# DeepFM on one core: tile 14 fetched line by line, left-over terms made by GpSimd, and the last field transposed without its squares

## The chip, the cores and the metric

The kernel runs on one core of a Trainium2 chip (trn2). The metric is the device time of one execution in microseconds (us). Before the change it is 145.49 us, the median of three runs (145.2 to 145.5).

## The reference, cut to what matters

```python
B, F, V, E = (2048, 26, 12500, 16)      # D1, D2 = 64, 32
linear_term = fm_bias + lin_w[f_ix, idx].sum(axis=1)
e = fm_emb[f_ix, idx]
s = e.sum(axis=1)
fm_out = linear_term + 0.5 * ((s * s).sum(axis=-1) - (e * e).sum(axis=(1, 2)))
d = dnn_emb[f_ix, idx].reshape(B, F * E)
h = relu(d @ W1 + b1)
h = relu(h @ W2 + b2)
dnn_out = (h @ W3 + b3)[:, 0]
return sigmoid((stack([fm_out, dnn_out], axis=1) @ Wf + bf)[:, 0])
```

The three tables lie together as lines of 33 numbers (16 for the network, 16 for the factorization machine, 1 linear), 26 x 12,500 of them. An index beyond the table counts as its last line. In 22 of the fields nearly every index does so, and in four (the "direct" fields) most don't.

## The kernel before, in words

2048 samples are 16 tiles of 128, in 8 halves of two tiles. **Direct fields** (4): the line of every sample is fetched. GpSimd does it, one gather of 128 lines for one tile and field (line 434). For tile 14, three of its four fields are fetched instead one line at a time, by SyncE (288 lines) and ScalarE (96), each with a DMA whose address is a number in a register (lines 369 to 377). A register load (line 373) takes 32 of the numbers from SBUF; they got there by three DMAs into `single_at` (line 394). **The other 22 fields**: the few indices that don't fall on the last line of their table are sorted into 45 columns of 128 entries by VectorE and TensorE (0 to 52 us), and GpSimd gathers each column into `pool`. What finds no place in a column is "left over"; `left_i` counts it. With the inputs at hand the count is 0, and the branch for it is never taken.

The work is a fixed list of 37 units. Units 0 to 3 are direct ones (tiles 0 to 7), 16, 23 and 30 too (tiles 8 to 13), 34 is tile 14, 35 the first three direct fields of tile 15, 36 its last field ("field"). The others are "visits": two pairs of a column and a half. For each unit VectorE prepares the operands (`spread_fields`, `match_samples`, `sum_direct`), ScalarE copies the network part of direct lines (`put`, line 1079), TensorE transposes (`turn`, lines 932, 936, 944), ScalarE copies the result to SBUF (`keep`, line 1093), and TensorE multiplies by W1 and adds up in PSUM (`first`, lines 971, 979, 987). When a half is complete, ScalarE and VectorE finish it: `end_first` (ReLU, line 1098), `end_fm` (lines 857 and 860), `second` (line 1001), `end_second` (line 1104), `third` (the logit, line 1009) and `end_third` (sigmoid, line 1112). Tiles 14 and 15 are finished one by one.

Every engine runs its own list in order, and semaphores tie them together. TensorE does `turn(k)`, `first(k - 1)`, then `second` and `third` of finished halves; ScalarE does `put(k)`, `keep(k)` and the `end_` steps. GpSimd's list is: direct gathers of tiles 0 to 7, columns 0 to 19, tiles 8 and 9, columns 20 to 29, tiles 10 and 11, columns 30 to 39, tiles 12 and 13, columns 40 to 44, field 3 of tile 14, and tile 15.

After unit 11 VectorE reads `left_i` into a register and branches over `add_left`, which would make the left-over terms with GpSimd's gathers. Then `left_ready` is raised. TensorE adds `left_wide` (zero here) to each half, two matmuls at line 957: for halves 0 to 3 when they close, for 4 to 7 when they open. In unit 36, VectorE's `square_field` writes the sum of squares of the last field behind its line, and the transpose takes both (34 rows). At line 1015 `stay_busy` makes matmuls whose result nobody reads.

Of the kernel before, what the change touches and what calls it, by code (L numbers as in the profile page):

```python
# [17 lines left out]
def deepfm_kernel(nc, r_idx, rows_dram, fm_bias, W1, b1, W2, b2, W3, b3, Wf, bf, out, V, DIRECT):  # L18
# [39 lines left out]
    FIRST = 2  # L58
    assert V < KEY and CELLS * KEY < 1 << 24 and TILES % (2 * HT) == 0 and HT * P <= 256
# [11 lines left out]
    LOWS = sorted({low(c, h) for c, h in VISITS})  # L71
    assert all(GSTEP * (h // 2) <= c < GSTEP * (h // 2) + GCOLS for c, h in VISITS)
# [58 lines left out]
    LEFT_AT = 11  # L131
    LATE = 4
    FINAL = []
    for h in range(NH - 1):
        FINAL += [max([CLOSES[h]] + [k + 2 for k in FINAL[-1:]] + [LEFT_AT + 1])]
# [6 lines left out]
    BEYOND = len(PARTS) - 3  # L142
    assert FINAL[BEYOND] == NEAR - 1 and all(k + 3 < NEAR for k in FINAL[:BEYOND])
    assert all(UNITS[k][0] == "visits" for k in range(NEAR, NEAR + 3))
    assert all(FINAL[h] < OPENS[h + 4] for h in range(NH - 4)) and OPENS[LATE] > LEFT_AT + 1
    AHEAD = 4

    with ExitStack() as ctx:
# [104 lines left out]
        last_field = sb("last_field", [P, ROW + 1])  # L253
        last_field_squares = sb("last_field_squares", [P, E])
        w1_field = sb("w1_field", [ROW + 1, WIDE])
# [6 lines left out]
        left_place = sb("left_place", [P, NG, CELLS], U32)  # L262
        left_col = sb("left_col", [P, NG, CELLS], U32)
        left_a = sb("left_a", [P, NG, CELLS])
        left_b = sb("left_b", [P, NG, CELLS])
        left_c = sb("left_c", [P, NG, CELLS])
        left_low = sb("left_low", [P, NG, CELLS])
# [31 lines left out]
        h2_ps, logit_ps = end_bank[0:D2, 0:SPAN], end_bank[:, SPAN:SPAN + TILES]  # L299

# [45 lines left out]
        left_added = sem("left_added")  # L346
# [21 lines left out]
        def fetch_singles(engine, start, stop):  # L368
            numbers = [engine.alloc_register(f"number{b}") for b in range(BATCH)]
            for j, (t, i) in enumerate(SINGLES):  # L370
                engine.wait_ge(single_made[j], 16)
                for first in range(start, stop, BATCH):
                    engine.load(numbers, single_at[:, j * P + first:j * P + first + BATCH])
                    for b in range(BATCH):
                        byte = bass.RuntimeValue.of_register_unchecked(numbers[b], min_val=0, max_val=4 * F * V * ROW)
                        engine.dma_start(direct[first + b:first + b + 1, t, i, :].bitcast(U8),
                                         row_bytes[:, bass.ds(byte, 4 * ROW)]).then_inc(single_landed[j], 16)
# [10 lines left out]
        def _(sp):  # L388
# [13 lines left out]
            sp.dma_start(w1_field[E:ROW + 1, D1:WIDE], ident[0:TERMS, 0:TERMS]).then_inc(w1_field_loaded, 16)  # L402
            fetch_singles(sp, 0, P - BY_ACT)
# [6 lines left out]
        def _(gp):  # L410
# [26 lines left out]

            for kind, n, i in FETCHES:
                if kind == "direct":
                    if i == 0 and n in (0, HT):  # L440
                        gp.wait_ge(direct_made, 1 if n < HT else 2)
                    if (n, i) == (TILES - 1, DIRECT - 1):
                        fetch(last_field[:, 0:ROW], direct_row[:, n, i:i + 1], last_field_landed)
                    else:
                        fetch(direct[:, n, i, :], direct_row[:, n, i:i + 1], direct_landed[n])
# [7 lines left out]
            with gp.If(left > 0):  # L453
# [4 lines left out]
                gp.wait_ge(left_rows_made, 1)  # L458
                for f in range(S):
                    if f:  # L460
                        gp.wait_ge(left_added, f)
                    gp.dma_start(left_w1[:], W1[f * E:(f + 1) * E, :].unsqueeze(0).broadcast_to([P, E, D1])
                                 ).then_inc(left_w1_loaded, 16)
                    for t in range(TILES):
                        fetch(left_in[:, t, :], left_row[:, t // HT, f, t % HT:t % HT + 1], left_landed)

        @block.vector
        def _(dve):
# [8 lines left out]

            left_steps = [0]

            def left_step(ins):  # L480
                ins.then_inc(left_stepped, 1)
                left_steps[0] += 1

            def left_settle():
                dve.wait_ge(left_stepped, left_steps[0])
# [21 lines left out]

            def over_halves(table):
                return table[:].rearrange("p f q -> p (f q)").unsqueeze(1).broadcast_to([P, NH, HCELLS])

            def by_half(t):
                return t[:].rearrange("p g (d k) -> p (g d) k", d=2)
# [207 lines left out]
            def add_left():  # L720
                left_step(nc.vector.tensor_scalar(left_place[:], places[:], float(P - 1), None, ALU.add))
                left_settle()
                dve.wait_ge(left_tables_made, 2)
                left_step(nc.vector.tensor_scalar(left_col[:], left_place[:], 7, None, ALU.logical_shift_right))
                left_step(nc.vector.tensor_scalar(left_c[:], half_no[:], -PACE / 4, float(-1 - 4 * FIRST), ALU.mult,
                                                  ALU.add))
                left_settle()
# [145 lines left out]
            for k in range(NEAR):  # L873
# [25 lines left out]
        def _(pe):  # L899
# [61 lines left out]
            def first(k):  # L961
# [30 lines left out]
                if k in FINAL[:LATE]:  # L992
                    last = add_left(FINAL.index(k), True)
# [184 lines left out]
```

## Time and profile before

| | |
|---|---|
| time, median of 3 runs | 145.49 us |
| the profiled execution | 145.13 us |
| its span, first to last instruction | 143.4 us |
| TensorE busy | 83.1 us (58%) |
| VectorE busy | 113.3 us (79%) |
| ScalarE busy | 35.1 us (24%) |
| GpSimd busy | 102.3 us (71%) |
| mean granted TensorE clock | 0.988 |
| DMA | 2.82 MB, mean 20 GB/s |

How to read it: the busy shares are averages over a first part, in which the columns are sorted (TensorE nearly idle up to 57 us), a middle in which VectorE, ScalarE and TensorE work on units while GpSimd gathers, and an end in which the last tiles are finished step by step. An engine's busy share says nothing of what its neighbour waits for; the chain of work that ended last and the timelines do. DMA issues and register loads don't count as busy, so SyncE and much of ScalarE's work show only in the timelines. The granted clock is 1 at TensorE's 2.4 GHz level and 0.5 at its 1.2 GHz level.

### The profile page before, as it was taken

What the parts mean: (1) busy time and instruction counts of PE and PEld (TensorE: products, weight loads), DVE (VectorE), ACT (ScalarE), POOL (GpSimd) and SP (SyncE); (2) the same over time, 40 slices, a digit from 0 to 9 for tenths busy, and PEclk for the clock granted to TensorE, in tenths of its full rate; (3) what the DMA queues carried; (4) which work ended last, traced back from release to release, by engine and by line L of the source; (5) the groups of instructions that cost most, each with busy time, mean ns of one, the idle gap of its engine ahead of it and who ended that gap; (6) DMA issues with size and microseconds to landing.
All of it is one profiled execution on the core that took longest, in us unless ns stands there. A gap on an engine that the chain in (4) does not pass through costs nothing.

```text
span 143.4 us, 2582 instructions
## 1 busy us (share of the span) xinstructions
PE 83.1 (58%) x454; PEld 57.0 (40%) x454; DVE 113.3 (79%) x422; ACT 35.1 (24%) x76; POOL 102.3 (71%) x120
## 2 busy tenths in 40 slices
PE   0020000002303200899998499899997999979992
PEld 0000000002202200577775366666755676656541
DVE  3799999999999999999995687679794978356340
ACT  3300300000000000323333024434444334423541
POOL 5777777777777777777777777777777777777700
PEclk9999999999999999999999969999999999999999
DMA  3143211111111111111111111111111111111100
GB/s 85 9 68 62 41 15 19 17 15 15 10 15 15 19 19 15 17 13 12 15 17 17 17 15 14 17 12 17 14 15 15 21 14 12 17 19 14 14 9 2
DMA packets 8113, 2.82 MB, mean 20 GB/s; under 512 B 6247, under 2 KB 8071, under 8 KB 8093
## 3 DMA queue, kind: packets, MB, share of 16 engines
q0 software_dynamic: 3392, 1.80, 11.6%
q10 hardware_dynamic: 2928, 0.44, 1.7%
q1 hardware_dynamic: 1773, 0.38, 1.4%
q14 instruction: 16, 0.13, 0.3%
q8 instruction: 4, 0.07, 0.2%
HBM read 2.60 MB, written 0.01 MB: 18 GB/s over the span
## 4 chain that ended last, share of the span: by engine, by line
POOL 62%; issue 21%; PE 8%; DMA 3%; ACT 2%; DVE 1%; POOLq 0%; DVEq 0%
POOL direct L434 36%; POOL pool L434 26%; PE sums L987 2%; DMA direct<-in_rows,direct_row 2%; PE xt L944 2%; DMA idx_first<-in_r_idx 1%; PE sums L971 1%; PE end_bank L1009 1%; PE xt L932 1%; PE end_bank L1001 1%; ACT h L1098 1%; ACT ends L1104 1%; ACT x L1093 0%; PE tables L1015 0%; POOLq L452 0%
## 5 line engine op out<-in xcount | busy, mean ns | idle before, releaser
L434 POOL DMA_INDIRECT direct<-in_rows,direct_row x60 | 57.0, 949 | 19.0 <-issue 18.0
L434 POOL DMA_INDIRECT pool<-in_rows,pool_row x45 | 42.5, 943 | 13.7 <-issue 13.7
L944 PE MATMUL xt<-to_sample,pool 128*114 128x256 f32 x106 | 29.4, 402 | 2.6 <-DVE pool L826 2.6
L987 PE MATMUL sums<-x,w_win 114*82 114x256 f32 x106 | 28.7, 389 | 0.1
L1093 ACT COPY x<-xt 114x512 f32<-114x512 f32 (+3 forms) x37 | 19.1, 520 | 39.0 <-PE xt L944 27.6
L805 DVE TENSOR_SCALAR to_sample<-tables,sample 128x256 f32<-128x256 f32 x53 | 25.1, 474 | 0.0
L944 PEld LDWEIGHTS xt<-to_sample,pool 128*114 128x114 f32 x106 | 18.3, 185 | 10.2 <-issue 6.3
L987 PEld LDWEIGHTS sums<-x,w_win 114*82 114x82 f32 x106 | 16.0, 155 | 6.3 <-ACT x L1093 0.6
L820 DVE TENSOR_TENSOR pool<-tables,pool 128x192 f32<-128x192 f32 (+1 forms) x27 | 9.4, 350 | 5.6 <-issue 2.8
L659 DVE TENSOR_TENSOR to_slot<-slot_i,tables 128x3072 bf16<-128x3072 uint32 x4 | 13.4, 3345 | 0.0
L857 DVE TENSOR_SCALAR fm_line<-sums,fm_scale,fm_shift 18x256 f32<-18x256 f32 (+1 forms) x9 | 4.6, 511 | 11.0 <-PE sums L957 4.2
L932 PE MATMUL xt<-ident,direct_wide 128*114 128x128 f32 x32 | 7.5, 367 | 9.5 <-DVE direct_wide L842 7.4
L1079 ACT COPY direct_wide<-direct 128x128 f32<-128x128 f32 (+2 forms) x9 | 2.6, 288 | 38.3 <-issue 38.3
L803 DVE TENSOR_SCALAR tables<-tables,got_field 128x6 f32<-128x6 f32 x53 | 11.8, 222 | 0.0
L909 PE MATMUL sums<-ones,left_over 128*1 128x1 f32 x2 | 0.2, 164 | 18.0 <-DVE left_over L650 18.0
L932 PEld LDWEIGHTS xt<-ident,direct_wide 128*114 128x114 f32 x32 | 5.7, 240 | 12.3 <-issue 9.8
L909 PEld LDWEIGHTS sums<-ones,left_over 128*1 128x1 f32 x2 | 0.1, 80 | 18.7 <-DVE left_over L650 18.7
L914 PE MATMUL xt<-moved,to_slot 128*128 128x48 bf16 x48 | 2.3, 215 | 8.6 <-DVE moved L663 8.6
L971 PE MATMUL sums<-x,w_direct 114*82 114x256 f32 (+1 forms) x18 | 6.5, 447 | 0.0
L826 DVE TENSOR_REDUCE pool<-squares 128x2 f32<-128x32 f32 (+1 forms) x27 | 5.1, 188 | 0.9
L1104 ACT ACTIVATE ends<-end_bank,b2c 32x256 f32<-32x256 f32 (+1 forms) x9 | 4.0, 441 | 7.2 <-PE end_bank L1001 7.2
L914 PEld LDWEIGHTS xt<-moved,to_slot 128*128 128x128 bf16 x48 | 2.0, 118 | 8.8 <-DVE moved L663 8.8
(150 smaller groups left out, 114.4 us busy)
## 6 DMA issues: line engine op xcount, KB each, us to landing
direct<-in_rows SPq DMA_DIRECT2D x288, 0.1 KB
direct<-in_rows ACTq DMA_DIRECT2D x96, 0.1 KB
direct<-in_rows,direct_row POOLq DMA_INDIRECT x60, 2.5
pool<-in_rows,pool_row POOLq DMA_INDIRECT x45, 2.5
w_win<-in_W ACTq DMA_DIRECT2D x17, 24.0 KB
idx<-in_r_idx SPq DMA_DIRECT2D x1, 208.0 KB, 2.7
w_rows<-in_W SPq DMA_DIRECT2D x1, 88.0 KB
single_at<-single_byte SPq DMA_DIRECT2D x3, 0.5 KB, 3.6
```

The source lines that it names most:

```text
L434: nc.gpsimd.indirect_dma_start(out=rows, out_offset=None, in_=rows_dram, in_offset=bass.IndirectOffsetOnAxis(ap=numbers, axis=0)).then_inc ...
L659: nc.vector.tensor_tensor(to_slot[:, mine, :], slot_i[:, mine].unsqueeze(2).broadcast_to([P, SLOTS, P]), sample_no[:, 0:P].unsqueeze(1).br ...
L803: step(nc.vector.tensor_scalar(field_is[m % AHEAD][:, j, :], sample_no[:, 0:WIN], float(low(c, h)), got_field[:, c:c + 1], ALU.add, ALU.is ...
L805: ins = nc.vector.tensor_scalar(to_sample[:, m % AHEAD, j, :], sample_no, float(SPAN * h), sample[:, c:c + 1], ALU.add, ALU.is_equal)
L820: nc.vector.tensor_tensor(pool[:, slots, X_SPREAD].rearrange("p c (w e) -> p c w e", e=E), field_is[m % AHEAD][:, 0:n, :].unsqueeze(3).bro ...
L826: nc.vector.tensor_reduce(pool[:, slots, X_SQ], squares[m % 2][:, 0:n], AX.X, ALU.add).then_inc(squares_made, 1)
L932: last = nc.tensor.matmul(xt[k % 2][0:D_ROWS, j * P:(j + 1) * P], lhsT=direct_wide[:, t + j, :], rhs=ident[:], start=True, stop=True)
L944: last = nc.tensor.matmul(xt[k % 2][0:X_ROWS, j * SPAN:(j + 1) * SPAN], lhsT=pool[:, v, TURN], rhs=to_sample[:, m % AHEAD, j, :], start=Tr ...
L971: last = nc.tensor.matmul(sums(h, all_rows, t, tiles), lhsT=w1_direct[:], rhs=x[k % 2][0:D_ROWS, 0:tiles * P], start=k == OPENS[h], stop=h ...
L987: last = nc.tensor.matmul(sums(h, all_rows, HT * h, HT), lhsT=w1_win[:, LOWS.index(low(c, h)), :], rhs=x[k % 2][0:X_ROWS, j * SPAN:(j + 1) ...
L1093: nc.scalar.copy(x[k % 2][0:rows, 0:width], xt[k % 2][0:rows, 0:width]).then_inc(x_kept, 1)
L1104: nc.scalar.activation(ends[0:D2, t * P:(t + n) * P], h2_ps[:, 0:n * P], ACT.Relu, bias=b2c[:, 0:1]).then_inc(h2_kept, 1)
```

## The change

All four fields of tile 14 are now fetched line by line: 512 lines, of which SyncE issues 300 (90 of them ahead of its new branch), ScalarE 112 ahead of the units and 100 between the units 2 to 29. The registers are loaded in batches of 30, 28 and 25. GpSimd's gather of field 3 of tile 14 goes. The 17 DMAs that fill `w1_win` become one. The left-over terms are made by GpSimd, in its branch; the count is read by SyncE, which raises `left_ready`; VectorE has no branch any more. TensorE adds `left_wide` when a half opens, for all eight. The last field's squares are no longer in the transposed operand: VectorE multiplies them by a scale, and TensorE adds them by a matmul of one column straight into the logit of tile 15, which lies in another PSUM bank. At the end, the transpose of tile 15 comes ahead of the logit of tile 14, two filling matmuls there go and one more is replaced by the squares' matmul.

The diff, cut to its core:

```diff
-    SINGLES = [(SINGLE_TILE, i) for i in range(3)]
+    SINGLES = [(SINGLE_TILE, i) for i in range(DIRECT)]
...
-    BATCH = 32
-    BY_ACT = 32
+    BY_SP, SP_AHEAD, SP_BATCH = 300, 90, 30
+    ACT_FIRST, ACT_BATCH = 112, 28
+    PER_UNIT, UNIT_BATCH = 4, 25
+    BETWEEN = len(SINGLES) * P - BY_SP - ACT_FIRST
+    BATCH_UNITS = 1 + UNIT_BATCH // PER_UNIT
...
+    BETWEEN_FROM = 2
+    BETWEEN_TO = BETWEEN_FROM + BATCH_UNITS * (BETWEEN // UNIT_BATCH)
...
+        last_logit = xt[N % 2][:, 0:1]
...
+        def fetch_singles(engine, start, stop, numbers):
+            for first in range(start, stop, len(numbers)):
+                load_bytes(engine, numbers, first)
+                for b, number in enumerate(numbers):
+                    fetch_single(engine, number, first + b)
...
-            fetch_singles(sp, 0, P - BY_ACT)
+            numbers = [sp.alloc_register(f"number{b}") for b in range(SP_BATCH)]
+            fetch_singles(sp, 0, SP_AHEAD, numbers)
+
+            sp.wait_ge(left_zeroed, 1)
+            sp.wait_ge(left_known, 1)
+            left = sp.value_load(left_i[0:1, 0:1], min_val=0, max_val=B * S)
+            with sp.If(left > 0):
+                sp.wait_ge(left_filled, 1)
+            sp.sem_inc(left_ready, 1)
+            fetch_singles(sp, SP_AHEAD, BY_SP, numbers)
...
-                if k == LEFT_AT:
-                    dve.wait_ge(left_zeroed, 1)
-                    left = dve.value_load(left_i[0:1, 0:1], min_val=0, max_val=B * S)
-                    with dve.If(left > 0):
-                        add_left()
-                    dve.sem_inc(left_ready, 1)
...
-                    pe.wait_ge(last_field_squared, 1)
-                    last = nc.tensor.matmul(xt[k % 2][0:ROW + 1, 0:P], lhsT=last_field[:], rhs=ident[:],
+                    pe.wait_ge(last_field_landed, 16)
+                    last = nc.tensor.matmul(xt[k % 2][0:ROW, 0:P], lhsT=last_field[:], rhs=ident[:],
...
-                        if opening and h >= LATE:
-                            last = add_left(h, False)
-                if k in FINAL[:LATE]:
-                    last = add_left(FINAL.index(k), True)
+                        if opening:
+                            last = add_left(h)
...
+            def add_square():
+                pe.wait_ge(x_kept, N - 1)
+                pe.wait_ge(last_field_squared, 1)
+                nc.tensor.matmul(last_logit, lhsT=ident[:], rhs=last_field_square[:], start=True,
+                                 stop=False)
...
             second(len(PARTS) - 2)
             stay_busy(1)
+            turn(N - 2)
             third(len(PARTS) - 2)
-            stay_busy(2)
-            turn(N - 2)
             turn(N - 1)
             first(N - 2)
             first(N - 1)
-            stay_busy(1)
+            add_square()
             second(len(PARTS) - 1)
...
-            for i, f in enumerate(LOWS):
-                act.dma_start(w1_win[TERMS:X_ROWS, i, 0:D1], W1[f * E:(f + WIN) * E, :]).then_inc(w1_loaded, 16)
+            windows = bass.AP(W1.tensor, W1.offset, [[D1, WIN * E], [E * D1, len(LOWS)], [1, D1]])
+            act.dma_start(w1_win[TERMS:X_ROWS, :, 0:D1], windows).then_inc(w1_loaded, 16)
...
+            def fetch_between(k):
+                batch, n = divmod(k - BETWEEN_FROM, BATCH_UNITS)
+                at = BY_SP + ACT_FIRST + batch * UNIT_BATCH
+                if n == 0:
+                    load_bytes(act, numbers[:UNIT_BATCH], at)
+                else:
+                    for b in range(PER_UNIT * (n - 1), UNIT_BATCH if n == BATCH_UNITS - 1 else PER_UNIT * n):
+                        fetch_single(act, numbers[b], at + b)
+
             for k in range(NEAR):
                 put(k)
                 keep(k)
+                if BETWEEN_FROM <= k < BETWEEN_TO:
+                    fetch_between(k)
...
             put(N - 2)
+            keep(N - 2)
             end_third(len(PARTS) - 2)
-            keep(N - 2)
             keep(N - 1)
```

## Rows read from the trace of the kernel before

**Rows 1.** The page: chain by engine, and GpSimd's gathers of the costliest groups.

```profile
POOL 62%; issue 21%; PE 8%; DMA 3%; ACT 2%; DVE 1%; POOLq 0%; DVEq 0%
...
L434 POOL DMA_INDIRECT direct<-in_rows,direct_row x60 | 57.0, 949 | 19.0 <-issue 18.0
L434 POOL DMA_INDIRECT pool<-in_rows,pool_row x45 | 42.5, 943 | 13.7 <-issue 13.7
```

**Rows 2.** The chain that ended last, from 118 us: start us, us, what.

```profile
122.69 2.64 DMA direct<-in_rows,direct_row
...
135.34 0.38 PE sums L971 x2
...
137.11 0.35 PE end_bank L1009 x2
...
138.21 0.34 PE xt L936 x2
...
139.02 0.39 PE sums L979 x2
```

**Rows 3.** VectorE's timeline, 120 us to the end: start us, us, engine, line.

```profile
132.67 0.26 DVE L837 TENSOR_TENSOR direct_squares<-direct 128x64 f32<-128x64 f32 x1 [0.77 <-DMA direct<-in_rows,direct_row]
...
133.15 0.22 DVE L842 TENSOR_REDUCE direct_wide<-direct_squares 128x1 f32<-128x64 f32 x1
...
136.88 0.20 DVE L842 TENSOR_REDUCE direct_wide<-direct_squares 128x1 f32<-128x48 f32 x1
```

**Rows 4.** GpSimd's timeline, 110 us to the end.

```profile
130.18 0.94 POOL L434 DMA_INDIRECT direct<-in_rows,direct_row  x1 [0.30 <-issue]
...
135.17 0.94 POOL L434 DMA_INDIRECT last_field<-in_rows,direct_row  x1 [0.30 <-issue]
```

**Rows 5.** SyncE: register loads of line 373 (ns min/median/max), then its timeline.

```profile
L373 SPq TENSOR_LOAD <-single_at x9: 2032/2156/2394, 10.0 to 111.8; - x9
...
5.21 1.87 SPq L394 DMA_DIRECT2D single_at<-single_byte  x3
...
12.45 112.11 SPq L376 DMA_DIRECT2D direct<-in_rows  x288
```

**Rows 6.** VectorE: lines 882 and 883, then its timeline behind them.

```profile
L882 DVEq TENSOR_LOAD <-left_i x1: 545/545/545, 75.9 to 75.9; - x1
...
L883 DVEq COMPARE_BRANCH  x1: 72/72/72, 76.8 to 76.8; - x1
...
79.95 0.36 DVE L820 TENSOR_TENSOR pool<-tables,pool 128x192 f32<-128x192 f32 x1 [2.83 <-issue]
```

**Rows 7.** ScalarE's timeline; ACTq is its queue.

```profile
15.34 1.28 ACT L1068 COPY left_wide<-zero_row 128x1312 f32<-128x1312 f32 x1 [8.80 <-issue]
17.63 37.16 ACTq L376 DMA_DIRECT2D direct<-in_rows  x96
...
110.04 0.29 ACT L1079 COPY direct_wide<-direct 128x128 f32<-128x128 f32 x1
```

**Rows 8.** TensorE's timeline, 54 to 128 us.

```profile
71.25 1.03 PE L944 MATMUL xt<-to_sample,pool 128*114 128x256 f32 x4
...
72.98 1.03 PE L944 MATMUL xt<-to_sample,pool 128*114 128x256 f32 x4
...
80.94 1.12 PE L944 MATMUL xt<-to_sample,pool 128*114 128x256 f32 x4 [2.56 <-DVE pool L826]
...
83.57 1.88 PE L944 MATMUL xt<-to_sample,pool 128*114 128x256 f32 x4
...
86.14 0.60 PE L957 MATMUL sums<-ident,left_wide 128*82 128x128 f32 x4
86.58 1.03 PE L944 MATMUL xt<-to_sample,pool 128*114 128x256 f32 x4
...
126.51 0.67 PE L932 MATMUL xt<-ident,direct_wide 128*114 128x128 f32 x4 [0.83 <-DVE direct_wide L842]
```

**Rows 9.** TensorE by windows: window, us, busy (count), granted clock, DMA share, GB/s.

```profile
82.00:85.30 3.30, 3.30 (x10) 0.50 0.12 13
```

More of the change, by code:

```diff
@@ L142, in deepfm_kernel @@
     BEYOND = len(PARTS) - 3
+    BETWEEN_FROM = 2
+    BETWEEN_TO = BETWEEN_FROM + BATCH_UNITS * (BETWEEN // UNIT_BATCH)
+    assert BETWEEN_TO <= NEAR
     assert FINAL[BEYOND] == NEAR - 1 and all(k + 3 < NEAR for k in FINAL[:BEYOND])
     assert all(UNITS[k][0] == "visits" for k in range(NEAR, NEAR + 3))
-    assert all(FINAL[h] < OPENS[h + 4] for h in range(NH - 4)) and OPENS[LATE] > LEFT_AT + 1
+    assert all(FINAL[h] < OPENS[h + 4] for h in range(NH - 4))
     AHEAD = 4
@@ L366, in deepfm_kernel, with load_bytes, fetch_single @@
         row_bytes = rows_dram.rearrange("n r -> (n r)").unsqueeze(0).bitcast(U8)
-        def fetch_singles(engine, start, stop):
-            numbers = [engine.alloc_register(f"number{b}") for b in range(BATCH)]
-            for j, (t, i) in enumerate(SINGLES):
+        def load_bytes(engine, numbers, first):
+            for j in range(first // P, (first + len(numbers) - 1) // P + 1):
                 engine.wait_ge(single_made[j], 16)
[L372 to L377, printed above, removed]
+            engine.load(numbers, single_at[:, first:first + len(numbers)])
+        def fetch_single(engine, number, r):
+            j, p = divmod(r, P)
+            t, i = SINGLES[j]
+            byte = bass.RuntimeValue.of_register_unchecked(number, min_val=0, max_val=4 * F * V * ROW)
+            engine.dma_start(direct[p:p + 1, t, i, :].bitcast(U8), row_bytes[:, bass.ds(byte, 4 * ROW)]
+                             ).then_inc(single_landed[j], 16)
+        def fetch_singles(engine, start, stop, numbers):
[3 more added lines that the diff above has]
+                    fetch_single(engine, number, first + b)
         def await_direct(engine, t, fields):
@@ L442, in _ @@
                     if (n, i) == (TILES - 1, DIRECT - 1):
-                        fetch(last_field[:, 0:ROW], direct_row[:, n, i:i + 1], last_field_landed)
+                        fetch(last_field[:], direct_row[:, n, i:i + 1], last_field_landed)
                     else:
@@ L457, in _ @@
                                channel_multiplier=0, allow_small_or_imprecise_dtypes=True).then_inc(left_tables_made, 1)
[L458 to L465, printed above, removed]
+                add_left()
+            gp.sem_inc(left_filled, 1)
         @block.vector
@@ L1008, in third @@
                 for i in range(t, t + n):
-                    last = nc.tensor.matmul(logit_ps[:, i:i + 1], lhsT=ends[:, i * P:(i + 1) * P], rhs=out_weights[:],
-                                            start=True, stop=True)
+                    last = nc.tensor.matmul(logits(i, 1), lhsT=ends[:, i * P:(i + 1) * P], rhs=out_weights[:],
+                                            start=i < TILES - 1, stop=True)
                 last.then_inc(logit_done, 1)
+            def add_square():
[3 more added lines that the diff above has]
+                                 stop=False)
             def stay_busy(n):
@@ L1086, in keep @@
                 elif kind == "field":
-                    rows, width = ROW + 1, P
+                    rows, width = ROW, P
                 else:
```

213 lines of the change are left out of this document (123 added, 90 removed).

## The prediction, made before the change was run

> **What bounds the kernel now.** I read the page first, then the chain that ended last, then the timelines of single engines, backwards from the end. The chain gives GpSimd 62% and the "issue" gaps, nearly all of them between its instructions, 21% of the span: 60 gathers into `direct`, 45 into `pool` and one into `last_field`, 0.94 us each and 0.30 us apart [rows 1]. But the chain leaves GpSimd long before its last gather: it leaves by the landing of tiles 12 and 13 (122.69 + 2.64 = 125.33) [rows 2], after which VectorE sums them and TensorE starts on them at 126.51 [rows 8], while GpSimd goes on to 136.1 [rows 4]. From 126.51 on TensorE has a backlog. Tile 14 is summed from 132.67 and ready at 133.37 [rows 3], yet its product with `w1_direct` only starts at 135.34 [rows 2]. After that the end is a ladder of single steps: ReLU, W2, ReLU, logit (done at 137.46), two filling matmuls, the transposes of tile 15 and of the last field (the latter 0.34, from 138.21), their two products (the last 0.39, from 139.02) [rows 2], and the same ladder again for tile 15. So two things count: what delays TensorE between 126.51 and 135.3, and how long the ladder is. One gather less on GpSimd matters only as far as the ladder waits for it.
>
> The sum is made on the profiled execution: 145.13 us, of which 143.4 is span; the rest is taken as unchanged. It lies 0.36 under the median 145.49 of the runs, so I add my difference to the median.
>
> **Part 1, GpSimd.** One gather goes, (14, 3). It stands behind the last column, so everything up to 130.18 keeps its time, the three gathers of tile 15 and the one of the last field come 1.25 us sooner (one pace of 0.94 + 0.30), and the last starts at 133.92 in place of 135.17 [rows 4]. Its squares now start as soon as VectorE is free of tile 15, at 136.88 + 0.20 = 137.08, not 0.5 us behind that, when their line has landed. The left-over instructions on GpSimd are inside a branch that this data doesn't take; they cost nothing but their place in the program.
>
> **Part 2, SyncE and tile 14.** Before, SyncE issued 288 lines as 9 register loads of 32 (2.16 us each) and DMAs, from 10.0 to 12.45 + 112.11 = 124.56 [rows 5]. The loads take 19.4 us; the other 95.2 us over 288 is 0.330 us for a DMA, small hold-ups included. A load of a single number took 0.55 us [rows 6], so one of 30 should be some 2.06. Now: ten batches, 10 x 2.06 + 300 x 0.330 = 119.6 us, from 10.0 + 0.6 (a fourth transfer of `single_at`, 1.87/3), ending at 130.2. To it comes the branch on the left-over count, moved here from VectorE. On VectorE the load was at 75.9 and the branch at 76.8, 0.9 us, and VectorE stood 2.83 us before the next instruction at 79.95 [rows 6]. On SyncE it jumps over one wait and not over some hundreds of instructions, so the stop is bounded by 0 and 2.8; I take 0.1, as nothing far has to be reached. Issue ends at 131.2 (134.0 at the upper bound). From end of issue to landing I allow 1 to 2.6 us: the chain's gather took 2.64 from its start [rows 2], a one-line transfer should be nearer to 1. That gives tile 14 at 132.2 to 133, against 132.67. TensorE takes its transpose only at 134.5, in the backlog, so this part is free up to a landing of 133.7.
>
> A rule bears on this. The Trainium skill (Runtime: NRT & Kernel Launch, section Instruction fetch mechanics) says that a taken branch whose target isn't among the instructions already loaded must wait for a fetch. By it the far jump of VectorE costs what it did, and the near one on SyncE nothing; without it, by the row alone, it is 2.8 us and rival C.
>
> **Part 3, ScalarE.** 112 lines ahead of the units, in four batches of 28, against 96 before. Those took 37.2 us with two loads inside [rows 7], (37.2 - 2 x 2.2)/96 = 0.34 us each; now 4 x 1.95 + 112 x 0.34 = 45.9. 17 DMAs into `w1_win` become one, and the copy at 15.34 moves up to about 8, so the 112 end near 55, where the 96 ended (54.8). If the one big DMA takes as long to issue as the 17, which stood ahead of 15.34, they end at 62 and the first units start 5 us late. Then 100 lines between units 2 and 29: 4 DMAs (1.3 us without hold-ups) in most, 5 (1.6) in every seventh, a load of 25 numbers (some 1.85) in units 2, 9, 16 and 23. Cover: at 15.34 ScalarE copies for 1.28 us, and its next instruction, a register load, runs at the same time (the DMAs behind it start at 17.63) [rows 7]. So the queue issues while the engine copies and while it would wait for TensorE; a unit gives it 1.73 us (71.25 to 72.98 [rows 8]), and 1.3 fits. Queued behind the DMAs are the ReLUs, the sigmoid and the next copy to `direct_wide`. For that one it matters: before unit 23 the copy ran at 110.04 [rows 7], right behind a ReLU; with 1.6 us of DMAs ahead it comes 0.8 later, ahead of unit 16 0.5 later, and in unit 3 0.8 later, behind the first load. In all 2.1 us of TensorE's time. Bounds: 0, and, if DMAs and copies did not overlap, 0.3 to 0.5 per unit, 10 us.
>
> **Part 4, VectorE's branch and the left-over products.** VectorE stood 2.83 us for the branch and TensorE 2.56 with it (to 80.94) [rows 6, 8]. Behind that, from 82 to 85.3, the granted clock was 0.50, the 1.2 GHz level, and four matmuls took 1.88 us in place of 1.03 [rows 8, 9]: 1.7 us lost. Four of the eight left-over additions (0.44 us for two tiles, next start less own start [rows 8]) move from units 12 to 18 to units 0 to 3, where TensorE is still slow: 1.8 us leave the middle and 2.4 to 3.5 are added early. Count: unit 12 started at 80.94. TensorE did units 4 to 11 without a stop, so its start moves by -2.6 (stop gone) + 2 (early additions, the last half warm) + 0.8 (unit 3): about 81.2. From there to unit 30 minus 1.7 (clock), minus 1.8 (additions), plus 1.3 (units 16 and 23): 2.2 us less, 1.9 in all. Columns are no limit there. But unit 30 cannot start earlier: its lines land at 125.3 whatever TensorE does [rows 2, 3]. So all of it turns into a longer wait ahead of 126.51: 0.8 us before [rows 8], about 2.5 now (1.5 to 3.5). **Gain at the end: nothing.**
>
> **Part 5, the ladder.** New order after tile 14's product (unchanged, done 135.7): W2, filling, transpose of tile 15, logit of 14, transpose of the field, the products. The transpose waits for VectorE's 137.08 [rows 3] plus 0.12: 137.2 to 137.45. Then the logit (0.35) to 137.8, the field's transpose (0.34) to 138.14, its copy on ScalarE (0.3, as the small copy in [rows 7]) to 138.45, its product (0.39) to 138.9. Before, that product ended at 139.02 + 0.39 = 139.41 [rows 2]. The squares' matmul comes behind the products, beside the ReLU on ScalarE. It replaces a filling matmul; bounds 0 (the ReLU hides it) and 0.3. **Gain 0.5** (bounds 0.1 and 0.9, the latter if ScalarE's copies overlap better).
>
> Sum: parts 1 to 4 nothing, part 5 -0.5: span 142.9, profiled 144.6, and from the median 145.49 - 0.5 = **145.0 us**.
>
> **Rivals.**
> B, slower: the clock. The wait ahead of unit 30 grows to about 2.5 us, and 2.56 us of standing is just what came before the only fall of the clock inside the work [rows 8, 9]; 0.8 us ahead of 126.51 brought none. If it falls there again for about as long, TensorE, which is the bound from 126.51 to 135.3, loses 1.7 as before; less 0.5 this is +1.2, 146.7 us. It decides from a wait of about 2.5 us; below that it may go either way, since I have no row between 0.8 and 2.56. For it: the length. Against it: ScalarE may slow the units and so fill the wait. The Trainium skill (TensorE: Matmul & The Clock Gate, Part 1) has the same rule, that idleness halves the clock and activity gives it back; by it the time saved in the middle does harm at the end.
> C, slower: SyncE's branch costs the 2.8 us that VectorE's row shows. Tile 14 lands at 135.0 or later, is ready at 136.2, and its product ends at 137.4 in place of 135.7; less 0.5 this is +1.2, 146.7. For it: the only branch with work behind it. Against it: the near target.
> D, slower: ScalarE's DMAs and copies don't overlap, or the single `w1_win` DMA is slow; units fall behind by 5 to 10 us against 2.5 us of room: +2 to +7. Against it: the overlap at 15.34.
> E: the ladder shrinks by 0.9 to 1.3, as tile 15 also gets ahead: 144.4.
> Not what it says: the branch on left-over terms could be taken if rounding by GpSimd changed the count; but the count is VectorE's, unchanged. Nil.
>
> **Chances.** Forecast 0.44, B 0.30, C 0.13, D 0.05, E 0.08. 0.2% (0.29 us) is about what a measurement of this kernel can tell. Of the forecast's case a fifth lies within 0.29 us, of B's a fifth too (a fall that is short or partly covered): same 0.15. Faster 0.35 + 0.08 = 0.43, slower 0.42. With cases on both sides the range runs from E to beyond B and C: 144.4 to 147.0; the forecast's own is 144.6 to 145.4.
>
> **What would show it.** VectorE without a gap near 79 us; granted clock 1.00 at 82 to 85 us, and the rows at 126 to 131 decide B. SyncE's last line issued at 131 (134: C). VectorE's sum of tile 14 at 132 to 133.7. ScalarE's DMAs spread to about 122 us while unit 30 still starts at 126.5 (later: D). The last product ends at 138.9. Wrong if TensorE isn't the bound between 126.5 and 135, or if unit 30 starts at another time.

## The result, and the profile after

| | before | after |
|---|---|---|
| time, us, median of 4 (lowest to highest) | 145.48 (145.2 to 145.5) | 168.24 (167.97 to 169.83) |
| profiled execution, us | 145.13 | 168.10 |
| its span, us | 143.4 | 166.4 |
| mean granted clock | 0.988 | 0.913 |

The ratio is 1.159 (95% interval 1.155 to 1.163): 16% slower, 23 us in place of the half microsecond gained that I forecast, and far outside the range. Some executions of a kernel take over 1.5% more than its fastest; the medians and ratios below leave them out. The page says at once where to look. This is its fourth part, the chain that ended last:

```profile
SPq 75%; issue 14%; PE 5%; DMA 2%; DVE 1%; ACT 0%; DVEq 0%
SPq L395 46%; SPq L389 26%; DMA idx<-in_r_idx 2%; SPq L419 1%; PE tables L1068 1%; PE xt L982 1%; PE end_bank L1048 1%; DMA direct<-in_rows 1%; PE sums L1020 1%; PE sums L1036 1%; SPq L427 0%; SPq L433 0%; PE sums L1028 0%; SPq L423 0%; SPq L424 0%
```

Before, GpSimd's gathers carried the chain [rows 1]. Now it is SyncE's queue: line 395, the single-line DMAs, and line 389, the register loads, with 26% of the span. The loads of SyncE, then of ScalarE, then three single ones of SyncE, then its DMAs (ns min/median/max; first and last start, us):

```profile
L389 SPq TENSOR_LOAD <-single_at x10: 2249/4333/6332, 10.5 to 137.0; - x10
L389 ACTq TENSOR_LOAD <-single_at x8: 1912/2054/5547, 10.6 to 116.3; - x8
...
L389 SPq TENSOR_LOAD <-single_at x1: 2572/2572/2572, 10.5 to 10.5; - x1
L389 SPq TENSOR_LOAD <-single_at x1: 6332/6332/6332, 22.9 to 22.9; - x1
L389 SPq TENSOR_LOAD <-single_at x1: 2316/2316/2316, 39.5 to 39.5; - x1
...
13.13 140.02 SPq L395 DMA_DIRECT2D direct<-in_rows  x300
```

A median of 4333 over ten equal loads is the telling number: no load takes 4.3 us, it is the middle between two sorts. In their order the ten took 2.57, **6.33**, 2.32, **6.09**, 2.29, **6.33**, 2.31, **6.32**, 2.25 and **6.32** us. Before, loads of 32 numbers took 2.03 to 2.39 [rows 5]. Each starts 30 numbers, 120 bytes, behind the one before, so every second one starts 8 bytes beyond a multiple of 16 bytes (counted from the start of `single_at`), and those are the slow ones. ScalarE's loads in `single_at` start at 300, 328, 356, 384 (all multiples of four numbers) and took 2.1 us or less, then at 412 (1.91), and then at 437, 462 and 487, which are 1, 2 and 3 numbers beyond such a multiple: 5.52, 5.55 and 5.52.

SyncE's last line is issued at 153.15, where 124.56 was the end before [rows 5]. What stands behind it (VectorE, TensorE twice, ScalarE, TensorE by windows: window, us, busy, granted clock, DMA share, GB/s; and the product of tile 14 in the chain that ended last):

```profile
154.28 0.22 DVE L891 TENSOR_TENSOR direct_squares<-direct 128x64 f32<-128x64 f32 x1 [12.99 <-DMA direct<-in_rows]
...
136.69 0.66 PE L982 MATMUL xt<-ident,direct_wide 128*114 128x128 f32 x4 [1.24 <-issue]
155.09 0.74 PE L982 MATMUL xt<-ident,direct_wide 128*114 128x128 f32 x2 [10.51 <-DVE direct_wide L896]
...
101.12 0.46 ACT L1157 ACTIVATE ends<-end_bank,b2c 32x256 f32<-32x256 f32 x1 [5.23 <-issue]
...
154.00:164.00 10.00, 8.81 (x27) 0.50 0.01 2
...
156.68 0.43 PE sums L1020 x2
```

TensorE stood 10.5 us for tile 14, and then did the whole ladder at the half clock (0.50 is the 1.2 GHz level). The 23.0 us of span come apart in two: in the chain the product of tile 14 starts at 156.68 and not at 135.34 [rows 2], 21.3 us, and from it to the end of the span it takes 9.7 us and not 8.1, 1.6 us more. ScalarE's slow loads show as well: behind one of them its ReLU comes 5.2 us after the instruction before it, with "issue" for its cause, and unit 30 begins at 136.69 and not at 126.51 [rows 8]. But all of that lies in the shadow of SyncE.

### The profile page after: what moved, and what is told of

It is laid out like the page before. It is cut to its first block, busy times and chain, and to the rows that moved or that the text cites. A ratio compares the mean times of both kernels' runs of the same rounds, so it can differ in the third digit from the quotient of the medians.

```text
span 166.4 us, 2833 instructions
## 1 busy us (share of the span) xinstructions
PE 88.3 (53%) x453; PEld 60.3 (36%) x453; DVE 113.2 (68%) x423; ACT 34.6 (21%) x76; POOL 101.5 (61%) x119
## 4 chain that ended last, share of the span: by engine, by line
SPq 75%; issue 14%; PE 5%; DMA 2%; DVE 1%; ACT 0%; DVEq 0%
SPq L395 46%; SPq L389 26%; DMA idx<-in_r_idx 2%; SPq L419 1%; PE tables L1068 1%; PE xt L982 1%; PE end_bank L1048 1%; DMA direct<-in_rows 1%; PE sums L1020 1%; PE sums L1036 1%; SPq L427 0%; SPq L433 0%; PE sums L1028 0%; SPq L423 0%; SPq L424 0%
## 5 line engine op out<-in xcount | busy, mean ns | idle before, releaser
L468 POOL DMA_INDIRECT direct<-in_rows,direct_row x59 | 56.0, 950 | 18.8 <-issue 17.7
L1036 PE MATMUL sums<-x,w_win 114*82 114x256 f32 x106 | 30.1, 405 | 3.3 <-ACT x L1146 3.1
L994 PE MATMUL xt<-to_sample,pool 128*114 128x256 f32 x106 | 30.9, 418 | 0.0
L994 PEld LDWEIGHTS xt<-to_sample,pool 128*114 128x114 f32 x106 | 19.4, 193 | 7.0 <-issue 3.1
L1036 PEld LDWEIGHTS sums<-x,w_win 114*82 114x82 f32 x106 | 16.6, 162 | 10.1 <-ACT x L1146 4.2
L891 DVE TENSOR_TENSOR direct_squares<-direct 128x128 f32<-128x128 f32 (+2 forms) x9 | 2.4, 268 | 13.1 <-DMA direct<-in_rows 13.0
L1056 PE MATMUL end_bank<-out_weights,ends 50*128 50x1 f32 x30 | 4.7, 257 | 4.2 <-ACT ends L1157 4.2
L1056 PEld LDWEIGHTS end_bank<-out_weights,ends 50*128 50x128 f32 x30 | 4.1, 194 | 6.8 <-issue 5.4
```

The costliest lines, as they stand in the source:

```text
L468: nc.gpsimd.indirect_dma_start(out=rows, out_offset=None, in_=rows_dram, in_offset=bass.IndirectOffsetOnAxis(ap=numbers, axis=0)).then_inc ...
L994: last = nc.tensor.matmul(xt[k % 2][0:X_ROWS, j * SPAN:(j + 1) * SPAN], lhsT=pool[:, v, TURN], rhs=to_sample[:, m % AHEAD, j, :], start=Tr ...
L1036: last = nc.tensor.matmul(sums(h, all_rows, HT * h, HT), lhsT=w1_win[:, LOWS.index(low(c, h)), :], rhs=x[k % 2][0:X_ROWS, j * SPAN:(j + 1) ...
L1056: last = nc.tensor.matmul(logits(i, 1), lhsT=ends[:, i * P:(i + 1) * P], rhs=out_weights[:], start=i < TILES - 1, stop=True)
```

## The experiments

Each run was timed beside the kernel before on the same chip. In these longer series the kernel before scatters from 145.0 to 147.4 us around medians of 146.1 to 146.4; its first runs (145.2 to 145.5) were too few to show that, so the verdicts go by ratios. Profiled times are of single executions.

A part of this scatter lies behind all engines. These are the DMA of the output and its time to landing, first in the kernel before, then in e3_shift16 (below), which to all engines is the same kernel:

```profile
L406 SPq DMA_DIRECT2D out<-y x1: 387/387/387, 141.5 to 141.5; - x1
DMA to landing us min/median/max: 1.4/1.4/1.4
...
L406 SPq DMA_DIRECT2D out<-y x1: 387/387/387, 141.7 to 141.7; - x1
DMA to landing us min/median/max: 3.1/3.1/3.1
```

The second execution is 1.9 us longer (147.05 against 145.13), and 1.7 of it is this landing. In e4_loads (147.28) it takes 2.4 us, in e8_sizes 2.3, in all other profiles 1.4 or 1.5. Why it differs is open.

### The start of the load: three runs

**e1_aligned** keeps the whole change, and lets each load begin at the multiple of four numbers below its first one; up to three spare registers take what isn't wanted.

```diff
-            engine.load(numbers, single_at[:, first:first + len(numbers)])
+            ahead = first % 4
+            engine.load(spare[:ahead] + numbers, single_at[:, first - ahead:first + len(numbers)])
```

> The changed kernel, but a register load whose first number doesn't lie at a multiple of 16 bytes begins up to three numbers earlier, at such a multiple (the extra ones go into spare registers). Theory 1 (the start address decides): all 10 loads of SyncE take 2.1 to 2.4 us and all 8 of ScalarE about 2; SyncE's last line is issued near 133 us in place of 153; the time is 145 to 147 us. Theory 2 (the load is slow for some other reason, its count or its place in the program): every second load of SyncE stays at 6.3 us and the time at 168 us. Theory 3 (512 single lines are too many in any case): loads are fast, but the time stays above 150 us.

Measured: 146.59 us, ratio 1.003 (0.999 to 1.007). Its loads and SyncE's lines:

```profile
L390 SPq TENSOR_LOAD <-single_at x10: 1883/2186/2581, 10.5 to 120.5; - x10
L390 ACTq TENSOR_LOAD <-single_at x8: 1895/1994/2322, 10.5 to 108.7; - x8
...
13.13 119.34 SPq L396 DMA_DIRECT2D direct<-in_rows  x300
```

No load is slow any more although some read more numbers, and SyncE's last line is issued at 132.47, 20.7 us sooner; its ten loads took 43.1 us in all and take 22.1 now. The whole slowdown is gone with where the loads start.

**e2_shift8** and **e3_shift16** are the kernel before with `single_at` laid 8 or 16 bytes further; nothing else changes, and all loads stay at 32 numbers.

```diff
-                sp.dma_start(single_at[:, j * P:(j + 1) * P], single_byte[:, j:j + 1]).then_inc(single_made[j], 16)
+                sp.dma_start(single_at[:, j * P + 2:(j + 1) * P + 2], single_byte[:, j:j + 1]).then_inc(single_made[j], 16)
-                    engine.load(numbers, single_at[:, j * P + first:j * P + first + BATCH])
+                    engine.load(numbers, single_at[:, j * P + first + 2:j * P + first + BATCH + 2])
```

> The kernel before, with the numbers in single_at moved by 8 bytes; counts, batches and everything else as before. Theory 1: all 12 loads of 32 take some 6.3 to 6.7 us instead of 2.2; SyncE's last line comes 9 x 4.3 = 39 us later, near 163 us, and the time is near 175 us. Theory 2: loads stay at 2.2 us, time 145.5 us.

> The kernel before, with the numbers in single_at moved by 16 bytes. Theory 1 with 16 bytes as the unit: loads 2.2 us, time 145.5 us. If the unit is larger (32 or 64 bytes): all loads 6.3 us or more and 175 us.

Measured: 181.25 us, ratio 1.240 (1.232 to 1.248), for 8 bytes; 146.1 us, ratio 0.999 (0.995 to 1.003), for 16. The first is more than the 175 us expected: SyncE's last line is issued at 165.73, and TensorE does the ladder behind it at the half clock (0.50 from 170 to 178 us). SyncE's loads of the one and of the other:

```profile
L373 SPq TENSOR_LOAD <-single_at x9: 6652/6727/7000, 10.0 to 148.4; - x9
```

```profile
L373 SPq TENSOR_LOAD <-single_at x9: 2032/2138/2382, 10.0 to 111.4; - x9
```

So the fault needs no part of the change: the kernel before has it too when its numbers lie 8 bytes off, and 16 bytes do no harm.

### What a load costs by size: two runs

**e4_loads** put 13 loads of different sizes behind SyncE's lines in the kernel before.

> The kernel before, with 13 more register loads by SyncE behind its last line, where it only waits for the end: 1, 2, 4, 8, 16, 32 numbers from offset 0; 1 and 4 from offset 1; 4, 2 and 8 from offset 2; 4 from offset 3; 16 from offset 1 (offsets in numbers of 4 bytes). Theory 1: from offset 0 the time goes with the number of 16-byte pieces, about 0.25 to 0.3 us for each group of four (2.2 us for 32); from other offsets it goes with the number of registers, 0.2 us each (16 from offset 1: 3.3 us). If only the loads' number of registers counts: 16 take 1.2 us wherever they start. The kernel's time grows by at most some us, since the output waits for SyncE.

147.28 us in its one run. Inconclusive: the loads appear nowhere in the trace. Nothing reads their registers, which is the likely reason. The profile serves another question, below. **e8_sizes** is e1 with the first 90 lines read in uneven batches, each register used:

```diff
-            fetch_singles(sp, 0, SP_AHEAD, numbers, spare)
+            for first, n in [(0, 1), (1, 3), (4, 4), (8, 8), (16, 16), (32, 30), (62, 16), (78, 2), (80, 2), (82, 4), (86, 4)]:
+                load_bytes(sp, numbers[:n], first, [])
+                for b in range(n):
+                    fetch_single(sp, numbers[b], first + b)
```

> e1_aligned with SyncE's first 90 lines loaded in batches of 1, 3, 4, 8, 16, 30 numbers that start at offsets 0, 1, 0, 0, 0, 0 (in numbers of 4 bytes, modulo 4), then 16, 2, 2, 4, 4 at offsets 2, 2, 0, 2, 2. Theory: 0.3 us plus 0.2 us per register where the start is not at a multiple of 16 bytes (16: 3.5 us, 4: 1.1), and 0.3 us plus 0.25 us per group of four registers where it is (16: 1.3 us, 30: 2.1). If the length alone sets the time, equal lengths take equal times.

155.09 us in its one run, as a slow load and many small ones put SyncE's last line at 139.31. SyncE's loads, one by one: 8, 16 and 30 numbers from a multiple of four; 16 from number 62; 2 from 80; 4 from 82:

```profile
L390 SPq TENSOR_LOAD <-single_at x1: 772/772/772, 15.7 to 15.7; - x1
L390 SPq TENSOR_LOAD <-single_at x1: 1217/1217/1217, 19.2 to 19.2; - x1
L390 SPq TENSOR_LOAD <-single_at x1: 2343/2343/2343, 26.1 to 26.1; - x1
L390 SPq TENSOR_LOAD <-single_at x1: 3515/3515/3515, 38.1 to 38.1; - x1
...
L390 SPq TENSOR_LOAD <-single_at x1: 732/732/732, 48.3 to 48.3; - x1
L390 SPq TENSOR_LOAD <-single_at x1: 1109/1109/1109, 49.8 to 49.8; - x1
```

Four numbers from a multiple of four took 0.56. Nearly all of it fits one reckoning: about 0.35 us, and 0.21 us for each read, where a read brings four numbers if the load starts at a multiple of 16 bytes and four are still wanted, and one otherwise. 16 numbers are then 0.35 + 4 x 0.21 = 1.19 (1.22 measured) against 0.35 + 16 x 0.21 = 3.7 (3.52); 30 from an odd start 6.65 (6.32 to 6.33 in the change); two numbers are two reads either way (0.73); and 30 from a multiple are seven reads of four and two of one, 2.24 (2.34 measured), more than 32, eight reads, 2.03. In e1 SyncE's loads of 30 took 2.25 to 2.58 us, and those to which two spare numbers were added, 32 in all, 1.88 to 2.12. That a read brings four is how I read these times; no row shows it. Once off, the whole load stays off: 30 numbers from 8 bytes beyond don't become two single ones and seven groups of four, which would be 2.24 us and not 6.3. The Trainium skill (Runtime: NRT & Kernel Launch, section Instruction fetch mechanics) puts a register load, of those from HBM that it tells of, at some 200 ns for each register, in bulk too. The loads here are from SBUF. This trace agrees where the start is off (6.32 over 30 is 0.211) and not where it isn't (2.34 over 30 is 0.078).

### ScalarE alone

**e10_sp_aligned** takes only SyncE's loads down to the multiple of four; ScalarE's three stay as in the change.

```diff
-            ahead = first % 4
+            ahead = min(len(spare), first % 4 if first < BY_SP else 0)
```

> The changed kernel with the start rounded down for SyncE's loads only; ScalarE's three loads from unaligned starts stay at 5.5 us. In the changed kernel unit 30 started at 136.7 in place of 126.5, which SyncE can't have caused; so this kernel should keep that and end near 156 us: of the 22.8 us that the change cost, some 10 would be ScalarE's loads alone, hidden behind SyncE's 20. If SyncE's loads were all that counts, it comes to 146.6 us.

153.38 and 160.22 us in its two runs. SyncE is done at 132.59, yet unit 30 begins at 135.13, against 126.45 in e1:

```profile
135.13 0.66 PE L984 MATMUL xt<-ident,direct_wide 128*114 128x128 f32 x4 [1.24 <-issue]
```

ScalarE's three loads alone cost 6.7 us in the profiled executions (153.38 less 146.66), less than the 10 expected. Unit 30 starts 8.7 us later, but the clock stays at 1.00 behind it (137 to 140 us) where e1's falls (below), and from unit 30 to the product of tile 14 it takes 8.5 us and not 10.1. In the change they cost nothing to be seen, because SyncE was later still. The second run, 7 us longer, has no profile; why is open.

### The clock, once the loads are right

In e1, TensorE's timeline around unit 30 and the end, then the windows, and last the products of tile 14 and of the last field in the chain:

```profile
126.45 0.66 PE L984 MATMUL xt<-ident,direct_wide 128*114 128x128 f32 x4 [3.17 <-DVE direct_wide L898]
126.95 1.58 PE L1038 MATMUL sums<-x,w_win 114*82 114x256 f32 x4
...
138.55 0.45 PE L984 MATMUL xt<-ident,direct_wide 128*114 128x128 f32 x2 [0.34 <-ACT direct_wide L1135]
...
82.00:85.30 3.30, 3.30 (x17) 1.00 0.11 16
127.40:130.60 3.20, 3.20 (x11) 0.50 0.09 11
141.00:144.00 3.00, 1.59 (x5) 0.50 0.03 3
...
136.67 0.38 PE sums L1022 x2
...
140.02 0.43 PE sums L1030 x2
```

This is rival B: the stop at 79 us and the fall of the clock behind it [rows 6, 9] are gone, the wait ahead of unit 30 is 3.17 in place of 0.83 [rows 8], and the clock falls there. The product of tile 14 starts at 136.67, 1.33 us later than before [rows 2]. The clock falls a second time behind the last product, from 141 us on. e4_loads, which to TensorE is the kernel before, has the same picture from the other side:

```profile
80.97 1.09 PE L958 MATMUL xt<-to_sample,pool 128*114 128x256 f32 x4 [2.56 <-DVE pool L840]
126.36 0.66 PE L946 MATMUL xt<-ident,direct_wide 128*114 128x128 f32 x4 [2.02 <-DVE direct_wide L856]
...
82.00:85.30 3.30, 3.30 (x19) 1.00 0.10 13
128.00:131.00 3.00, 3.00 (x10) 0.50 0.14 17
```

The same 2.56 us of standing as in [rows 8] brought no fall this time; nor did such a stand in e9_before_fill (below; 1.00 from 82.0 to 85.3), while in e3_shift16 it did (0.61). So in e4 units ran sooner, unit 30 waited 2.0, and behind that it fell; its product of tile 14 came 1.2 us later. A stand of 2 to 3 us may bring a fall or not, in one and the same kernel, and time saved in the middle can bring it at the end.

**e5_fill** is e1 with 12 matmuls of 512 columns whose result is written over, ahead of unit 30's transposes; **e6_fill_both** is e5 with two more filling matmuls back in the ladder; **e9_before_fill** gives the 12 to the kernel before.

```diff
             for k in range(NEAR):
+                if k == NEAR - 1:
+                    fill(k, 12)
                 turn(k)
```

> e1_aligned with 12 filling matmuls (512 columns, 0.22 us each, 2.6 us) by TensorE ahead of the transpose of unit 30, where it stands for 3.17 us. Rival B of the prediction (the wait lets the clock fall and costs 1.7 us): granted clock 1.00 from 126 to 131 us, unit 30 still starts at 126.5, the product of tile 14 ends near 135.7 and not 137.0, and the time is 1.0 to 1.7 us under e1_aligned, near 145.2. The other view (the clock there costs nothing that counts, or falls anyway): no change from e1_aligned, 146.6.

> e5_fill with two filling matmuls back in the last steps, behind the logit of tile 14 and behind the squares' matmul. If the fall of the clock at 141 us in e1_aligned (second 0.61 in place of 0.40, third 0.55 in place of 0.35) comes from the fillers that the change took out, these steps are at full clock here and the time is 0.3 to 0.5 us under e5_fill; if not, it is 0.1 to 0.3 us over it, by the fillers' own time.

> The kernel before with the same 12 filling matmuls ahead of unit 30 as e5_fill. They tell whether what e5_fill gains is the filling alone. If the clock's fall behind the wait ahead of unit 30 also hits the kernel before in a part of its runs (its trace beside e4_loads' has it at 127.8 to 131.3), its median falls by some 0.5 us and stands level with e5_fill or 0.3 us over it; if it never mattered there, it stays at the median of before or, with 2.6 us of filling in a wait of only 0.8 to 2.0 us, comes out up to 1.8 us slower in runs in which the wait is short.

| | median, us | ratio, 95% interval | clock at 127.4 to 130.6 |
|---|---|---|---|
| e1_aligned | 146.59 | 1.003 (0.999 to 1.007) | 0.50 |
| e5_fill | 145.52 | 0.999 (0.995 to 1.002) | 1.00 |
| e6_fill_both | 146.00 | 1.001 (0.997 to 1.005) | 1.00 |
| e9_before_fill | 146.37 | 0.999 (0.996 to 1.003) | 1.00 |

The filling of e5, and TensorE at tile 14 nine microseconds behind:

```profile
124.00 2.75 PE L1076 MATMUL xt<-to_slot,ones_b 128*128 128x512 bf16 x12
126.59 0.64 PE L984 MATMUL xt<-ident,direct_wide 128*114 128x128 f32 x4
...
135.40 0.45 PE L984 MATMUL xt<-ident,direct_wide 128*114 128x128 f32 x2 [0.56 <-DVE direct_wide L898]
...
127.40:130.60 3.20, 3.03 (x16) 1.00 0.10 12
```

The fill holds the clock, here and in the profiles of all five other runs that have it. Whole runs tell the same: their mean granted clock is 0.979 in e1 and 0.990 in e5. But the product of tile 14 comes at 136.20, only 0.4 us sooner than in e1 (136.59 in the same view) and not 1.7: with TensorE quick again it waits for tile 14's lines. That is a new bound, which the change itself made, as SyncE now issues 300 lines and is done 8 us later than before. Another 0.4 us of what e5 gains in its profile lies at the end, where its clock doesn't fall (1.00 from 141 to 142 us). e5's median is 1.1 us under e1's, as expected, but their ratios, each against the kernel before beside it, differ by 0.4% with intervals that overlap. In e6 the two matmuls in the ladder didn't hold the clock (0.50 from 140.0 on) and took their own time; as e5 has the full clock there without them, the fall in e1 doesn't come from their absence alone. The fill gives the kernel before nothing either.

### Moving tile 14's end

**e7_early** is e5, but the fourth gather taken from GpSimd is (13, 3) and not (14, 3), so that unit 30's lines land one pace sooner. **e11_batch20** is e7 with SyncE's loads in batches of 20; **e12_shares** is e11 with 20 lines given to ScalarE.

```diff
-    SINGLES = [(SINGLE_TILE, i) for i in range(DIRECT)]
+    SINGLES = [(SINGLE_TILE - 1, DIRECT - 1)] + [(SINGLE_TILE, i) for i in range(DIRECT - 1)]
```

```diff
-    BY_SP, SP_AHEAD, SP_BATCH = 300, 90, 30
+    BY_SP, SP_AHEAD, SP_BATCH = 300, 100, 20
```

```diff
-    BY_SP, SP_AHEAD, SP_BATCH = 300, 100, 20
+    BY_SP, SP_AHEAD, SP_BATCH = 280, 100, 20
-    PER_UNIT, UNIT_BATCH = 4, 25
+    PER_UNIT, UNIT_BATCH = 5, 30
```

> e5_fill, but the fourth set of 128 single lines is field 3 of tile 13 (fetched first) and no longer field 3 of tile 14, which GpSimd gathers again. If, as read, the end hangs on the landing of tiles 12 and 13 and on TensorE's backlog behind it, unit 30 starts at 125.2 in place of 126.45, the columns 40 to 44 also come 1.25 us sooner, and the time is 0.9 to 1.25 us under e5_fill. If tile 14 or the last gather set the end, there is no gain.

> e7_early with SyncE's registers loaded in batches of 20 (all starts at multiples of 16 bytes, five reads of four numbers each) in place of 30. In e7_early TensorE stood 1.67 us for tile 14, whose last lines SyncE issues at 132.5. By 0.3 us per load and 0.21 per read, 10 loads of 2.2 become 15 of 1.3: 1.6 us less. Tile 14 then lands at 132.1, TensorE doesn't wait for it, and the time is 1.2 to 1.6 us under e7_early: near 144.5 us, under both kernels. If tile 14's lines are not what e7_early waits for, no change.

> The kernel of e11_batch20 with 20 of SyncE's lines handed to ScalarE: SyncE 280 lines in loads of 20, ScalarE a hundred ahead of its work and five between the units (four before). All loads still start at a multiple of 16 bytes. In e11_batch20 SyncE's last line was issued at 132.4 and tile 14 still stood 0.96 us for it. Theory A (SyncE's last line is what bounds the end once the starts are aligned): 20 lines less of 0.33 us and a load less of 1.44 us bring the last line some 8 us sooner, near 124.5; tile 14 is transposed without a wait, at 133.2 to 133.7 instead of 134.6, unit 30 stays at 125.4 to 126, and the time is some 0.9 us under e11_batch20, near 144.0. Theory B (ScalarE has no room for a fifth transfer between two units): its issues go from 1.2 to 1.5 us per unit, the units come later, unit 30 begins after 126.5 and the time is that of e11_batch20 or more, 145 to 146.5.

| | median, us | ratio, 95% interval | unit 30 | tile 14 transposed | SyncE's last line | span |
|---|---|---|---|---|---|---|
| e7_early | 145.97 | 1.000 (0.996 to 1.005) | 125.44 | 134.96 | 132.49 | 143.7 |
| e11_batch20 | 144.88 | 0.993 (0.990 to 0.996) | 125.83 | 134.61 | 132.36 | 143.3 |
| e12_shares | 145.30 | 0.995 (0.991 to 1.000) | 126.61 | 134.34 | 124.42 | 142.9 |

TensorE at tile 14 in e7, in e11 and in e12, with VectorE ahead of unit 30 in e12:

```profile
134.96 0.44 PE L984 MATMUL xt<-ident,direct_wide 128*114 128x128 f32 x2 [1.67 <-DVE direct_wide L898]
```

```profile
134.61 0.45 PE L984 MATMUL xt<-ident,direct_wide 128*114 128x128 f32 x2 [0.96 <-DVE direct_wide L898]
```

```profile
134.34 0.38 PE L984 MATMUL xt<-ident,direct_wide 128*114 128x128 f32 x2
...
125.55 0.29 DVE L893 TENSOR_TENSOR direct_squares<-direct 128x128 f32<-128x128 f32 x1 [4.24 <-DMA direct<-in_rows,direct_row]
```

e7: unit 30 starts 1.15 us sooner than in e5, and TensorE gives it back at tile 14, where its wait grows from 0.56 to 1.67. e11: 0.7% faster than the kernel before, the lowest ratio of all; but not by the step I gave. SyncE's last line came 0.13 sooner and not 1.6, since a load has a part that doesn't shrink: its 15 loads took 21.9 us in all, and e7's ten took 22.1. Why the median fell by 1.1 us against e7 while the profiled executions differ by 0.5 isn't settled; the two ran on different chips, and their ratios' intervals just touch. e12: SyncE's end fell by 7.9 us as expected and tile 14 is no longer waited for, yet that is worth 0.27 us only. Here the last gather of tile 13, issued at 121.93, was summed at 125.55, 3.6 us later, where e11 has 2.6 us (121.58 to 124.17). So unit 30 started late, for its lines and not for ScalarE's fifth DMA between two units; whether more single lines at a time slow such a gather down is open (the mean busy share of the DMA engines from 122 to 124 us is 0.24 here and 0.13 in e11). The end is back to unit 30 and TensorE's work behind it, the bound of the kernel before, and the ratio isn't below e11's.

## Why the prediction was wrong

**The step that failed is the term "one of 30 should be some 2.06" of Part 2, and "a load of 25 numbers (some 1.85 us)" of Part 3.** I took both from loads of 32 and of 1, all of which start at multiples of 128 bytes or at the beginning of a buffer, and scaled them by their count. The change keeps the kind of instruction and nearly its size, but not the place where it starts. Five of SyncE's ten took 6.28 and three of ScalarE's eight 5.53. Unlike the branch, whose price I bounded by 0 and 2.8, these terms got no bound at all, though the rows held one. 32 numbers took 2.16 and one took 0.55 [rows 5, 6], so 31 more cost only 0.05 each there; but a load that gains nothing by being long could take up to 30 x 0.55 = 16.5 us, and no row told which sort the new loads would be. No rival had SyncE's loads in it. With the right size the sum of Part 2 goes to 131.2 + 5 x 4.22 = 152.3, and the landing, 1 to 2.6 behind, to 153.3 to 154.9; VectorE summed the lines at 154.28.

The other steps are judged by e1, where they stand clear of the fault.

**Part 1** held: the gather of the last field starts at 134.13 (133.92 predicted), and the fall of one gather in itself brought nothing.

**Part 2**, the rest: 300 x 0.330 held, with hold-ups. SyncE was done at 132.47, 1.3 later than my 131.2: its loads took 22.1 us in all and not 20.6. VectorE's sum starts 1.3 behind that, at 133.74, at the upper edge of the 132 to 133.7 I gave. So this part is not free: in e1 the half clock of TensorE covered it, and in e5, at full clock, TensorE stood 0.56 us for it. **Rival C** fell. The load, the branch and the next load on SyncE in e1:

```profile
L435 SPq TENSOR_LOAD <-left_i x1: 472/472/472, 47.7 to 47.7; - x1
...
L436 SPq COMPARE_BRANCH  x1: 58/58/58, 48.5 to 48.5; - x1
...
L390 SPq TENSOR_LOAD <-single_at x1: 1883/1883/1883, 48.8 to 48.8; - x1
```

From branch to next load it is 0.3 us at most, against 2.83 on VectorE [rows 6]. The rule of the Trainium skill that the prediction cites (Runtime: NRT & Kernel Launch, section Instruction fetch mechanics) has a taken branch wait for a fetch when its target isn't loaded. The trace agrees: behind the far branch the engine stood, and behind the near one it didn't.

**Part 3** held but for the loads: the 112 lines end at 56.37 (55 predicted), the one DMA of `w1_win` cost no 7 us, and DMAs are issued while ScalarE copies, so **rival D** fell. Four lines took 1.18 us beside a copy:

```profile
67.54 0.59 ACT L1149 COPY x<-xt 114x512 f32<-114x512 f32 x1 [1.37 <-PE xt L996]
67.61 1.18 ACTq L396 DMA_DIRECT2D direct<-in_rows  x4
```

**Part 4** had the direction right and its size short: VectorE has no gap near 79 us, and unit 12 starts at 78.58, where I had 81.2 from 80.94; the delays I charged for additions and for unit 3 hardly came. So the wait ahead of unit 30 was 3.17 and not 2.5, further into rival B's condition. **Rival B**, with 0.30 of the chances, is what the profile of e1 shows in its mechanism: the clock falls behind unit 30. That e1's 146.66 meets B's 146.7 is partly luck. From one profiled execution to the other it is 1.5 us and not 1.2: 1.3 more up to the product of tile 14, 0.3 less in the ladder, and 0.5 more behind the last product, by a second fall that B didn't have. As a ratio e1 is only 1.003 over the kernel before, which has executions with a fall behind unit 30 too (e4_loads). Even with the loads mended, then, the profile shows rival B and not my forecast.

**Part 5** gave two thirds: from the product of tile 14 to the last product it is 3.35 us (136.67 to 140.02) where it was 3.68 (135.34 to 139.02), 0.33 gained and not 0.5. Ahead of the transpose at 138.55 TensorE waits 0.34 for ScalarE's copy to `direct_wide`, which I had left out; I had only VectorE's sum there.

## What to carry to other kernels

When an instruction keeps its kind and changes its size or its start, check what all its rows in the trace have in common (here: every load began at a multiple of 16 bytes) and whether the change keeps it; a term scaled from such rows needs a bound like any unknown. A register load from SBUF should begin at a multiple of four numbers and best hold such a multiple, with spare registers if the batches don't fit. And a stall removed on an engine ahead of a fixed arrival only moves: here from 79 us to 126 us, where a fall of the clock can follow it too.

## What the runs showed of the hardware that I had not expected

- A register load that starts off a multiple of 16 bytes takes some 0.2 us for each number: 6.32 for 30, 6.73 for 32; from such a multiple 2.34 and 2.14. Four numbers still take 0.56 us, and batches of 20 in place of 30 saved 0.2 us in 300 numbers.
- The granted clock is no fixed answer to a stand: 2.56 us of it brought 0.50 behind it in one execution of the kernel before [rows 9] and 1.00 in another (e4_loads). The kernel before spreads over 145.0 to 147.4 us; a fall behind unit 30 cost 1.2 us in e4_loads, and the landing of the output, 1.4 us in most profiles and 3.1 in one, made 1.7 us in e3_shift16. How the runs without a profile share these isn't settled.
- A single-line DMA with its address in a register takes 0.30 to 0.34 us to issue on SyncE and on ScalarE alike, also beside ScalarE's own copy.
